# Newton iteration of the whitening matrix on 16 rows instead of 8, the output matrix scaled entry by entry on VectorE, and a new issue order

## The chip, the cores and the metric

One core of one Trainium2 chip runs the kernel. The metric is the device time of one execution in microseconds (us). The kernel before takes 429.58 us, the median of 3 runs (429.56 to 430.12).

## The reference: what is computed

`x` is (32, 128, 56, 56) in float32: 32 samples, 128 channels, 3136 pixels. The result is `x + zca(gn(x))`.

- `gn` normalises groups of 4 channels of one sample by their mean and variance (32 groups of 4 channels).
- `zca` takes 16 groups of 8 channels. Over all samples and pixels of a group it removes the channel means, forms the 8x8 covariance, adds 1e-4 to its diagonal, takes the inverse square root by an eigendecomposition, multiplies the 8 channels by it, and then by a weight and a bias of each channel.

```
cov = einsum('gim,gjm->gij', xg, xg) / M + EPS * eye(8)
e, v = eigh(cov);  proj = einsum('gik,gk,gjk->gij', v, rsqrt(e), v)
out = einsum('gij,gjm->gim', proj, xg) * weight + bias
return x + out
```

The eigendecomposition is replaced in the kernel by a polynomial iteration of 8 steps on 8x8 matrices.

## The kernel before

The work goes by the 16 channel groups `g`. One group (8 channels of 32 samples) is 256 rows of 3136 pixels: two tiles `s` of 128 partitions, each partition one channel of one sample. A ring of 7 groups lies in the on-chip memory (`ring`); SyncE issues the loads and stores, and a load waits for the store of the group seven before.

For each group these stages run:

- Statistics: DVE takes `bn_stats` of 16 chunks of 392 pixels (L341), aggregates them (`rows`, L347), PE averages over 4 channels (`mean_average`, `var_average`), DVE and ACT make the scale (`deviations`, `var_eps`, `stats_root`, `scales`).
- Normalise: 8 pieces of 768 or 832 pixels are normalised in place, 4 by POOL (L307) and 4 by ACT (L484).
- Gram matrix: each piece is split in a high (ACT, L496) and a low half (POOL, L315) of 16 bits, turned by DVE (L387) and multiplied by PE (`gram`, 98 products a group). DVE masks and sums the result (L392, L397).
- Solve: 21 hops. A hop is a few small products of PE (`hop`), read back by ACT or DVE (`read_hop`), then the next hop. MU and COV form the covariance from the Gram matrix and the means. Then the 8 steps: a hop M (hop 3, 5, ... 15; not in the first step) forms Z·Y and Y·Z, DVE makes the polynomial factor `pp` from them; a hop YUZ forms Y, its transpose U and Z, ACT copies the three back (8x24). T and V make a correction `res`; ROOT applies it and spreads the 8x8 root over 128 partitions; hop A builds the two 128x128 output matrices `a_t`: PE adds the identity and the product of the block matrix `pb` (DVE, L432) with a diagonal matrix `diag` (POOL, L324, with the row's normalisation and weight), and ACT copies them (128x256, L529).
- Apply and finish: 8 units of 2x392 pixels; PE multiplies by `a_t` (`apply`), ACT adds the shift and scales (L505). Then the store.

All products are recorded on one line of the helper, L546; the tiles tell them apart. A product in float32 shows as two records.

The order of the work is written out by hand: a period of 64 ticks for one group (L68 to L93). Each entry of the tables says at which tick of its group a piece is issued, so PE works in one period on the apply of group g-3, the solve of g-2 and g-1 and the Gram matrix of g-1 and g. Each engine issues strictly in that order, and a wait holds all that stands behind it. PE's order between two apply units is typically "YUZ hop, Gram piece, M hop, apply unit". The solve has two sets of buffers, for even and odd groups.

Of the kernel before, what the change touches and what calls it, by code (L numbers as in the profile page):

```python
# [57 lines left out]
HOP_YUZ = [2 * k + 2 for k in range(ITERS)]
# [1 line left out]
HOP_V, HOP_ROOT, HOP_A = HOP_T + 1, HOP_T + 2, HOP_T + 3  # L60
# [71 lines left out]
def zca_residual(nc: bass.Bass, x: bass.AP, weight: bass.AP, bias: bass.AP, const: bass.AP, out: bass.AP):  # L132
    with ExitStack() as ctx:
# [85 lines left out]
        s_mu = small(0, 17)  # L219
        s_cov = small(24, 32)  # L220
        s_my, s_mz, s_mm = small(32, 40), small(40, 48), small(32, 48)
        s_y, s_u, s_z, s_yuz = small(48, 56), small(56, 64), small(64, 72), small(48, 72)
        s_t = small(72, 80)
        s_v = small(80, 88)
        s_zx = small(96, 224)
        s_wmu = small(88, 89)
        s_root = small(224, 232, P)
        s_shift = small(232, 233, P)
        s_wb = ps_small[:, 0, 128:160]
# [438 lines left out]
```

## Time and profile before

| what | us |
|---|---|
| median of 3 runs | 429.58 |
| profiled execution: its time | 429.89 |
| its span (first to last instruction) | 428.10 |
| PE busy | 359.9 (84%) |
| ACT busy | 327.5 (77%) |
| POOL busy | 312.3 (73%) |
| DVE busy | 300.1 (70%) |
| granted TensorE clock | 0.994 of full speed |

Busy shares are over the whole span. It has a head without apply (to 78 us), a middle of equal periods of one group each, and a tail after the last loads are used up. The groups of rows below are taken from single periods, since the limits differ between head, middle and tail. Start-to-start times of consecutive rows of one engine tell what a piece costs that engine in its order; the duration in a row also holds the latency of the last instruction.

### The profile page before, as it was taken

How to read it: one execution, taken by the hardware profiler on the slowest of the kernel's cores; microseconds unless marked ns; L12 is line 12 of the kernel's file. 1: busy time of each engine (PE TensorE's matmuls, PEld its weight loads, DVE VectorE, ACT ScalarE, POOL GpSimd, SP SyncE). 2: the span in 40 equal slices, each digit the busy share in tenths (PEclk: the TensorE clock that was granted, in tenths of full speed). 3: DMA queues.
4: the chain of work that ended last, by engine and by line, in shares of the span. 5: the costliest groups of instructions: out<-in, count | busy, mean ns of one | idle time of the engine just before them, and what ended most of it. 6: DMA issues, size and time to landing. Idle time of an engine off the chain costs nothing.

```text
span 428.1 us, 10071 instructions
## 1 busy us (share of the span) xinstructions
PE 359.9 (84%) x3842; PEld 235.2 (55%) x3842; DVE 300.1 (70%) x851; ACT 327.5 (77%) x529; POOL 312.3 (73%) x228
## 2 busy tenths in 40 slices
PE   0114467999999999999999999999999999999892
PEld 0113356666565656565666666666666566655450
DVE  3678888878788787878788878887878774421000
ACT  1057675798989888898898989989898989944562
POOL 0079999797979889898979797979797989820000
PEclk9999999999999999999999999999999999999997
DMA  7999999458776786777877678776776999363657
GB/s 225 303 329 306 294 282 279 128 161 292 221 235 208 244 295 198 236 229 251 251 244 234 227 254 263 229 239 220 260 260 223 357 339 330 94 205 107 200 169 281
DMA packets 18896, 103.81 MB, mean 243 GB/s; under 512 B 6432, under 2 KB 6432, under 8 KB 14752
## 3 DMA queue, kind: packets, MB, share of 16 engines
q1 hardware_dynamic: 18848, 103.17, 75.3%
q8 instruction: 30, 0.49, 0.5%
q14 instruction: 18, 0.15, 0.1%
HBM read 51.77 MB, written 51.38 MB: 241 GB/s over the span
## 4 chain that ended last, share of the span: by engine, by line
PE 67%; ACT 11%; POOL 8%; issue 5%; DVE 4%; SPq 3%; DMA 1%
PE ps_apply L546 40%; PE ps_small L546 18%; PE ps_gram L546 7%; POOL hl_ring L315 6%; ACT ring L484 4%; ACT ring L505 3%; SPq L271 3%; POOL ring L307 2%; ACT hl_ring L496 2%; PE ps_stat L546 1%; DMA ring<-in_x_dram 1%; ACT yuz L515 1%; DVE pb L432 1%; DVE bn L341 1%; DVE t_ring L387 1%
## 5 line engine op out<-in xcount | busy, mean ns | idle before, releaser
L315 POOL TENSOR_TENSOR hl_ring<-ring,hl_ring 128x768 f16<-128x768 f32 (+1 forms) x128 | 236.5, 1863 | 21.3 <-ACT hl_ring L496 19.7
L546 PE MATMUL ps_apply<-ring,a_t 128*128 128x392 f32 x512 | 200.4, 517 | 0.0
L496 ACT CAST hl_ring<-ring 128x768 f16<-128x768 f32 (+1 forms) x128 | 136.1, 1066 | 11.2 <-POOL ring L307 9.3
L341 DVE BATCH_NORM_STATS2 bn<-ring 128x6 f32<-128x392 f32 x256 | 130.0, 540 | 10.5 <-DMA ring<-in_x_dram 10.5
L505 ACT ACTIVATE ring<-ps_apply,fin_add,scale 128x784 f32<-128x784 f32 x128 | 127.5, 996 | 9.7 <-PE ps_apply L546 8.0
L387 DVE STREAM_TRANSPOSE t_ring<-hl_ring 128x768 f32<-128x768 f32 (+1 forms) x128 | 124.4, 972 | 3.9 <-POOL hl_ring L315 3.9
L546 PEld LDWEIGHTS ps_apply<-ring,a_t 128*128 128x128 f32 x512 | 87.4, 190 | 42.6 <-ACT ring L505 2.7
L307 POOL TENSOR_SCALAR ring<-ring,y_mul,y_add 128x832 f32<-128x832 f32 x64 | 65.0, 1016 | 44.0 <-DVE dr L379 44.0
L546 PE MATMUL ps_gram<-t_ring 128*128 128x64 f16 x1568 | 71.8, 200 | 17.1 <-DVE t_ring L387 17.1
L546 PEld LDWEIGHTS ps_gram<-t_ring 128*128 128x128 f16 x1568 | 60.6, 102 | 26.3 <-DVE t_ring L387 18.7
L484 ACT ACTIVATE ring<-ring,y_add,y_mul 128x768 f32<-128x768 f32 x64 | 65.1, 1018 | 2.5 <-DVE y_add L377 2.5
L422 DVE SCALAR_TENSOR_TENSOR pp<-ps_small,cst 8x16 f32<-8x16 f32 x112 | 17.5, 156 | 67.5 <-PE ps_small L546 67.4
L515 ACT COPY yuz<-ps_small 8x24 f32<-8x24 f32 (+1 forms) x128 | 20.4, 159 | 38.0 <-PE ps_small L546 38.0
L546 PE MATMUL ps_small<-yuz 8*8 8x8 f32 x448 | 27.6, 166 | 6.6 <-ACT yuz L515 6.6
L546 PEld LDWEIGHTS ps_small<-yuz 8*8 8x8 f32 x448 | 16.0, 82 | 29.9 <-issue 17.8
L546 PE MATMUL ps_small<-yuz,pp 8*8 8x8 f32 x448 | 29.2, 165 | 0.0
L546 PEld LDWEIGHTS ps_small<-pp,yuz 8*8 8x8 f32 x224 | 11.5, 83 | 31.3 <-issue 25.1
L546 PE MATMUL ps_small<-pp,yuz 8*8 8x8 f32 x224 | 22.0, 168 | 2.9 <-DVE pp L422 2.8
L477 ACT ACTIVATE root<-ps_stat 128x2 f32<-128x2 f32 x16 | 2.8, 172 | 26.5 <-DVE ps_stat L362 26.5
L546 PEld LDWEIGHTS ps_small<-yuz,pp 8*8 8x8 f32 x448 | 18.3, 82 | 8.4 <-issue 8.4
L546 PE MATMUL ps_small<-wb,cst 8*128 8x32 f32 x2 | 0.6, 406 | 17.1 <-DMA wb<-in_L_conv_bias_dram 17.1
L546 PE MATMUL ps_small<-cst 128*128 128x128 f32 x64 | 14.6, 311 | 0.0
(64 smaller groups left out, 229.0 us busy)
## 6 DMA issues: line engine op xcount, KB each, us to landing
ring<-in_x_dram SPq DMA_DIRECT2D x256, 196.0 KB, 3.8
out_dram<-ring SPq DMA_DIRECT2D x128, 392.0 KB, 4.9
cst<-const_dram SPq DMA_DIRECT2D x1, 376.0 KB
wb<-in_L_conv_weight_dram SPq DMA_DIRECT2D x1, 0.5 KB
wb<-in_L_conv_bias_dram SPq DMA_DIRECT2D x1, 0.5 KB
```

The source lines that it names most:

```text
L271: sp.dma_start(ring[a::PAIRS, r, s, px], x_dram[g, s][:, a::PAIRS, px]).then_inc(x_landed[r][s][q], 16)
L307: nc.gpsimd.tensor_scalar(y, y, y_mul[:, i, s:s + 1], y_add[:, i, s:s + 1], ALU.mult, ALU.add).then_inc(y_pool_ready, 1)
L315: nc.gpsimd.tensor_tensor(hl[:, :, 0], ring[:, g % RING, s, px], hl[:, :, 1], ALU.subtract).then_inc(l_ready, 1)
L341: nc.vector.bn_stats(bn[:, g % 2, s, c, :], ring[:, g % RING, s, c * BN:(c + 1) * BN]).then_inc(bn_done, 1)
L387: nc.vector.transpose(words(t_ring[:, i % T_RING, 0:n]), words(hl_ring[:, i % HL_RING, 0:n])).then_inc(t_ready, 1)
L422: nc.vector.scalar_tensor_tensor(out=pp[:, e], in0=s_mm[e], scalar=POLY[it][1], in1=ai[:, 2 * CG * it:2 * CG * (it + 1)], op0=ALU.mult, op ...
L432: nc.vector.tensor_tensor(pb[:, e].rearrange("p (n c) -> p n c", c=CG), s_root[e].unsqueeze(1).broadcast_to([P, SAMPLES, CG]), k_("bmask") ...
L484: nc.scalar.activation(y, y, ACT.Identity, bias=y_add[:, i, s:s + 1], scale=y_mul[:, i, s:s + 1]).then_inc(y_act_ready, 1)
L496: nc.scalar.copy(hl_ring[:, i % HL_RING, 0:width(p), 1], ring[:, g % RING, s, px]).then_inc(h_ready, 1)
L505: nc.scalar.activation(ring[:, g % RING, s, px].rearrange("p (a b) -> p a b", a=2), ps_apply[:, i % 2 * 2:i % 2 * 2 + 2, 0:BANK], ACT.Iden ...
L515: nc.scalar.copy(dst, src).then_inc(solve_read[e], 1)
L546: return nc.tensor.matmul(out_, lhsT, rhs, start=start, stop=stop, skip_group_check=True)
```

## The change

The two 8x8 matrices of the iteration are kept as blocks of one 16x16 matrix in `wv` (W and its transpose V, with zero blocks), so that an M hop is one product on 16 rows for two on 8, and a step is two products for three. The zero and the doubled blocks come from wider COV products (6 products of 48 columns, for 3 of 8) and wider MU products (88 columns for 16). The output matrix is no longer built by PE: `bmask` times the 16 columns of `spread_in` (one 128x128 by 16 product in hop V) spreads the row scales; DVE multiplies 2x8 entries a row by the root, adds the identity entries and multiplies them out to 128x256 by the block mask. Hop A becomes hop SHIFT with one product; ACT's copy of `a_t` and POOL's `diag` go. The apply waits for `a_step`. The statistics take 14 chunks of 448 pixels. All order tables change. Unchanged parts are marked "...".

```diff
-BN = 392
+BN = 448
...
-BN_AT = [-64, -60, -59, -48, -48, -40, -39, -35, -31, -25, -20, -18, -17, -12, -10, -9]
-ROWS_AT = -4
-MEAN_PE_AT = 0
+BN_AT = [-64, -60, -56, -51, -44, -42, -37, -33, -31, -23, -19, -18, -18, -14]
+ROWS_AT = -5
+MEAN_PE_AT = 1
 DEV_AT = 2
-VAR_PE_AT = 5
-VAREPS_AT = 5
-ROOT_AT = 7
-SCALE_AT = 16
-Y_POOL = {0: 22, 2: 32, 4: 50, 6: 52}
-Y_ACT = {1: 21, 3: 38, 5: 51, 7: 66}
-H_AT = [21, 28, 37, 44, 48, 57, 68, 75]
-L_AT = [26, 32, 47, 50, 58, 70, 78, 86]
-T_AT = [35, 45, 51, 61, 67, 70, 84, 93]
-GRAM_AT = [40, 45, 57, 70, 71, 78, 85, 93]
-DIAG_AT = 118
+VAR_PE_AT = 4
+VAREPS_AT = 6
+ROOT_AT = 8
+SCALE_AT = 13
+Y_POOL = {0: 18, 2: 19, 4: 47, 6: 56}
+Y_ACT = {1: 28, 3: 38, 5: 56, 7: 70}
+H_AT = [20, 32, 40, 42, 44, 56, 71, 77]
+L_AT = [31, 42, 48, 49, 50, 69, 75, 82]
+T_AT = [36, 42, 50, 60, 70, 75, 83, 95]
+GRAM_AT = [41, 47, 56, 65, 72, 79, 87, 96]
 MASK_AT = 99
-SUM_AT = 100
-HOP_AT = [99, 103, 108, 111, 115, 120, 124, 128, 132, 136, 140, 144, 149, 152, 156, 160, 166, 168, 170, 176, 180]
-HOP_READ_AT = [102, 106, 110, 114, 118, 122, 126, 130, 134, 138, 141, 146, 150, 154, 158, 162, 166, 169, 174, 178,
-               185]
-APPLY_AT = [189, 196, 200, 212, 218, 227, 237, 245]
-FINISH_AT = [197, 200, 210, 220, 224, 236, 238, 257]
-STORE_AT = [222, 259]
+SUM_AT = 99
+HOP_AT = [95, 103, 108, 111, 115, 117, 124, 129, 132, 136, 140, 145, 151, 152, 156, 160, 166, 168, 170, 178, 185]
+HOP_READ_AT = [102, 106, 110, 114, 115, 122, 126, 130, 134, 138, 141, 146, 150, 154, 158, 162, 168, 169, 174, 179,
+               188]
+APPLY_AT = [189, 196, 206, 212, 219, 229, 236, 244]
+FINISH_AT = [197, 200, 207, 220, 223, 238, 241, 260]
+STORE_AT = [222, 262]
...
             def gram_sum(g):
+                nc.vector.tensor_tensor(spread_in[:, g % 2], id8w[:, g].unsqueeze(1).broadcast_to([P, TILES, CG]),
+                                        y_mul[:, g % STAT_RING].unsqueeze(2).broadcast_to([P, TILES, CG]), ALU.mult)
                 dve.wait_ge(gram_masked, g + 1)
-                nc.vector.tensor_reduce(g_red[:, g % 2], g_masked[:].rearrange("p (n i) -> p i n", i=CG),
-                                        AX.X, ALU.add).then_inc(gram_reduced, 1)
+                blocks = g_red[:, g % 2, 3 * CG:5 * CG].rearrange("p (b i) -> p b i", i=CG)
+                nc.vector.tensor_reduce(blocks, g_masked[:].rearrange("p (n i) -> p i n", i=CG).unsqueeze(
+                    1).broadcast_to([P, 2, CG, CG]), AX.X, ALU.add).then_inc(gram_reduced, 1)
...
                 if k == HOP_V:
                     dve.wait_ge(solve_mm[e], hop_done)
+                    nc.vector.tensor_copy(spread[:], s_spread[e].rearrange("p (s c) -> p s c", s=TILES)).then_inc(
+                        a_step, 1)
...
                 if k == HOP_ROOT:
                     dve.wait_ge(solve_mm[e], hop_done)
-                    nc.vector.tensor_copy(wmu[:, e], s_wmu[e])
-                    nc.vector.tensor_tensor(pb[:, e].rearrange("p (n c) -> p n c", c=CG),
-                                            s_root[e].unsqueeze(1).broadcast_to([P, SAMPLES, CG]),
-                                            k_("bmask").rearrange("p (n c) -> p n c", c=CG),
-                                            ALU.mult).then_inc(solve_read[e], 1)
-                if k == HOP_A:
-                    dve.wait_ge(solve_read[e], HOPS * (g // 2 + 1))
+                    dve.wait_ge(a_step, MATRIX_STEPS * g + 1)
+                    nc.vector.tensor_tensor(entries[:, 0], spread[:],
+                                            s_root[e].unsqueeze(1).broadcast_to([P, TILES, CG]),
+                                            ALU.mult).then_inc(a_step, 1)
+                    nc.vector.tensor_copy(wmu[:, e], s_wmu[e]).then_inc(solve_read[e], 1)
+                    dve.wait_ge(a_step, MATRIX_STEPS * g + 2)
+                    nc.vector.tensor_tensor(entries[:, 1], entries[:, 0],
+                                            k_("id8").unsqueeze(1).broadcast_to([P, TILES, CG]),
+                                            ALU.add).then_inc(a_step, 1)
+                    dve.wait_ge(a_step, MATRIX_STEPS * g + 3)
+                    nc.vector.tensor_tensor(a_t[:, e].rearrange("p s (n c) -> p s n c", c=CG),
+                                            entries[:, 1].unsqueeze(2).broadcast_to([P, TILES, SAMPLES, CG]),
+                                            k_("bmask").rearrange("p (n c) -> p n c", c=CG).unsqueeze(
+                                                1).broadcast_to([P, TILES, SAMPLES, CG]),
+                                            ALU.mult).then_inc(a_step, 1)
+                if k == HOP_SHIFT:
+                    dve.wait_ge(solve_mm[e], hop_done)
...
                 if u == 0:
-                    pe.wait_ge(solve_read[g % 2], HOPS * (g // 2 + 1))
+                    pe.wait_ge(a_step, MATRIX_STEPS * (g + 1))
...
                 if k == HOP_COV:
                     pe.wait_ge(gram_reduced, g + 1)
-                    product(s_cov[e], k_("sel"), g_red[:, e], True, False)
-                    product(s_cov[e], g_red[:, e], k_("sel"), False, False)
-                    ins = product(s_cov[e], mu[0:1, e, 0:CG], mu[0:1, e, CG:2 * CG], False, True)
+                    g_, m_, n_ = g_red[:, e], mu[0:1, e, 0:8 * CG], mu[0:1, e, 8 * CG:]
+                    for b in range(2):
+                        cols = slice(2 * CG * (1 - b), 2 * CG * (1 - b) + 6 * CG)
+                        rows = slice(2 * CG * (2 - b), 2 * CG * (3 - b))
+                        product(s_cov[e], sel[:, rows], g_[:, cols], b == 0, False)
+                        product(s_cov[e], g_[:, rows], sel[:, cols], False, False)
+                        ins = product(s_cov[e], n_[:, CG * (1 - b):CG * (3 - b)], m_[:, cols], False, b == 1)
                 if k in HOP_M[1:]:
-                    product(s_my[e], z, y)
-                    ins = product(s_mz[e], y, z)
-                if k in HOP_YUZ:
-                    if k != HOP_YUZ[-1]:
-                        product(s_y[e], u, p_)
-                        product(s_u[e], p_, u)
-                    ins = product(s_z[e], pt, k_("eye", CG) if k == HOP_YUZ[0] else z)
+                    ins = product(s_m[e], v, w)
+                if k in HOP_WV[:-1]:
+                    product(s_w[e], v, pp[:, e])
+                    ins = product(s_v_[e], pp[:, e], v)
+                if k == HOP_WV[-1]:
+                    ins = product(s_z[e], v[:, CG:], pp[:, e, 0:CG])
...
                 if k == HOP_V:
+                    product(s_spread[e], k_("bmask"), spread_in[:, e].rearrange("p s c -> p (s c)"))
                     product(s_v[e], z, tz[:, e])
...
-                if k == HOP_A:
-                    pe.wait_ge(diag_ready, TILES * (g + 1))
-                    product(s_shift[e], zx[:, e], wmu[:, e])
-                    for s in range(TILES):
-                        product(s_a[e][:, s * P:(s + 1) * P], k_("ident"), k_("ident"), True, False)
-                        ins = product(s_a[e][:, s * P:(s + 1) * P], pb[:, e], diag[:, e, s], False, True)
+                if k == HOP_SHIFT:
+                    ins = product(s_shift[e], zx[:, e], wmu[:, e])
```

In one period of 64 ticks the order of the pieces changes thus (read off the tables; g+0 is the group whose statistics are read in this period):

```
PE before: M3 mean W3 APPLY1 var gram3 gram4 M4 APPLY2 W4 gram5 M5 APPLY3 W5 gram6 M6 APPLY4 W6 gram7 M7 MU
           APPLY5 W7 COV T gram0 V W0 APPLY6 gram1 M1 ROOT W1 A APPLY7 M2 gram2 W2 APPLY0   (as the tables sort them)
PE after:  M3 mean gram3 W3 var APPLY1 M4 gram4 W4 APPLY2 gram5 M5 APPLY3 W5 gram6 M6 APPLY4 W6 MU M7 gram7
           APPLY5 W7 COV T gram0 V W0 APPLY6 M1 gram1 ROOT W1 APPLY7 M2 gram2 SHIFT W2 APPLY0
ACT after, from tick 28: fin3 y1 rdW6 fin4 high1 rdMU y3 rdW7 high2 rdT high3 high4 rdW0 rdV fin5 fin6 rdW1 y5 high5 rdW2
POOL after: low5 low6 y0 low7 y2 low0 low1 y4 low2 low3 low4 y6
```

(W is a YUZ hop before and a WV hop after; rd is the read of a hop, y, high and low the pieces of L484 or L307, L496 and L315, fin L505.)

## Rows read from the trace of the kernel before

**Rows 1.** Busy time by stretch: stretch, length, busy of PE, PEld, DVE, ACT, POOL, clock, DMA.
```profile
22.75:78.00 55.25, 29.53 (x391) 23.51 (x391) 46.90 (x117) 36.88 (x53) 53.32 (x38) 1.00 1.02 296
...
185.65:208.16 22.51, 21.73 (x240) 14.18 (x240) 18.58 (x54) 20.14 (x34) 19.53 (x15) 1.00 0.67 216
...
386.83:406.15 19.32, 17.11 (x109) 9.13 (x109) 1.69 (x10) 9.03 (x19) 0.00 (x0) 1.00 0.53 168
```

**Rows 2.** The chain that ended last, its shares of the span by engine.
```profile
PE 67%; ACT 11%; POOL 8%; issue 5%; DVE 4%; SPq 3%; DMA 1%
```

**Rows 3.** PE in one period: start, us, instruction, count, idle before and its releaser.
```profile
185.65 0.38 PE L546 MATMUL ps_small<-wmu,zx 8*128 8x1 f32 x2 [0.21 <-DVE pb L432]
185.95 0.49 PE L546 MATMUL ps_small<-cst 128*128 128x128 f32 x2
...
186.95 1.48 PE L546 MATMUL ps_apply<-ring,a_t 128*128 128x392 f32 x4
...
190.92 0.38 PE L546 MATMUL ps_stat<-mv,cst 128*128 128x2 f32 x2
191.25 0.20 PE L546 MATMUL ps_small<-pp,yuz 8*8 8x8 f32 x2
...
197.94 0.20 PE L546 MATMUL ps_small<-pp,yuz 8*8 8x8 f32 x2
...
198.17 0.53 PE L546 MATMUL ps_gram<-t_ring 128*128 128x64 f16 x12
198.99 0.25 PE L546 MATMUL ps_small<-yuz 8*8 8x8 f32 x4 [0.29 <-ACT yuz L515]
...
201.37 0.25 PE L546 MATMUL ps_small<-yuz 8*8 8x8 f32 x4
201.55 0.26 PE L546 MATMUL ps_small<-cst,dr 128*8 128x16 f32 x4
201.66 0.24 PE L546 MATMUL ps_small<-dr,cst 128*8 128x1 f32 x4
201.82 1.58 PE L546 MATMUL ps_apply<-ring,a_t 128*128 128x392 f32 x4
203.34 0.20 PE L546 MATMUL ps_small<-yuz,pp 8*8 8x8 f32 x2
203.47 0.20 PE L546 MATMUL ps_small<-g_red,cst 128*8 128x8 f32 x2
203.65 0.20 PE L546 MATMUL ps_small<-mu 1*8 1x8 f32 x2
203.78 0.20 PE L546 MATMUL ps_small<-yuz,cov 8*8 8x8 f32 x2
...
204.76 0.20 PE L546 MATMUL ps_small<-tz,yuz 8*8 8x8 f32 x2 [0.29 <-ACT tz L515]
```

**Rows 4.** Groups by form, whole span: count, busy us, mean ns, idle before.
```profile
L496 ACT CAST hl_ring<-ring 128x768 f16<-128x768 f32 x96 | 100.6, 1048 | 6.9 <-POOL ring L307 6.8
...
L324 POOL TENSOR_SCALAR diag<-cst,y_mul,wb 128x128 f32<-128x128 f32 x32 | 14.2, 455 | 0.0
...
L515 ACT COPY a_t<-ps_small 128x256 f32<-128x256 f32 x16 | 5.8, 360 | 4.0 <-PE ps_small L546 4.0
...
L432 DVE TENSOR_TENSOR pb<-ps_small,cst 128x128 f32<-128x128 f32 x16 | 4.3, 269 | 0.0
```

**Rows 5.** DVE in the same period: two steps of the scale, each waiting for the last.
```profile
195.25 0.17 DVE L375 RECIPROCAL y_mul<-scale 128x2 f32<-128x2 f32 x1
195.45 0.16 DVE L377 SCALAR_TENSOR_TENSOR y_add<-ps_stat,y_mul 128x2 f32<-128x2 f32 x1
```

**Rows 6.** POOL in the head: the first low part.
```profile
25.02 1.95 POOL L315 TENSOR_TENSOR hl_ring<-ring,hl_ring 128x832 f16<-128x832 f32 x1 [1.23 <-ACT hl_ring L496]
```

**Rows 7.** PE at the last group's root and last apply.
```profile
405.33 0.38 PE L546 MATMUL ps_small<-res,zx 8*128 8x8 f32 x2
...
407.45 12.21 PE L546 MATMUL ps_apply<-ring,a_t 128*128 128x392 f32 x36
```

More of the change, by code:

```diff
@@ L57 @@
 HOP_M = [None] + [2 * k + 1 for k in range(1, ITERS)]
[L58 removed]
+HOP_WV = [2 * k + 2 for k in range(ITERS)]
 HOP_T = 2 * ITERS + 1
[L60 removed]
+HOP_V, HOP_ROOT, HOP_SHIFT = HOP_T + 1, HOP_T + 2, HOP_T + 3
 HOPS = HOP_T + 4
+READS = HOPS - 1
+CW = 2 * CG
 ROWS, DEV, VAR, VAREPS, SCALED, Y_SET, STAT_OPS = 2, 3, 6, 7, 10, 12, 13
+MATRIX_STEPS = 4
 TICKS = 64
[L69 removed]
@@ L95 @@
 COLS = {}
 _at = 0
-for _name, _w in (("ident", P), ("avg", P), ("bmask", P), ("gmask", UNIT), ("sel", CG),
-                  ("e16", 2 * CG), ("expand", P), ("eps", CG), ("eye", CG), ("eye15", CG),
-                  ("ai", 2 * CG * ITERS)):
+for _name, _w in (("avg", P), ("bmask", P), ("gmask", UNIT), ("sel", 8 * CG), ("id8", CG),
+                  ("means", 11 * CG), ("expand", P), ("eps", CG), ("eye15", CG), ("wv0", 2 * CW),
+                  ("ai", CW * ITERS)):
     COLS[_name] = (_at, _at + _w)
@@ L124, in constants @@
     put("eps", eye * (ZCA_EPS / TRACE))
-    put("eye", eye)
     put("eye15", 1.5 * eye)
+    zero, eps = np.zeros((CG, CG)), eye * (ZCA_EPS / TRACE)
+    put("wv0", np.block([[zero, eps, zero, eye], [eye, zero, eps, zero]]))
     first = POLY[0][0] + POLY[0][1] * ZCA_EPS / TRACE
-    put("ai", np.concatenate([eye * a for a in [first] + [a for a, b in POLY[1:]] for _ in range(2)], 1))
+    put("ai", np.concatenate([np.eye(CW) * a for a in [first] + [a for a, b in POLY[1:]]], 1))
     return k
@@ L158, in zca_residual @@
         dr = sb("dr", [P, STAT_RING, TILES])
-        diag = sb("diag", [P, 2, TILES, P])
-        mu = sb("mu", [CG, 2, 2 * CG + 1])
+        id8w = sb("id8w", [P, GROUPS, CG])
+        spread_in = sb("spread_in", [P, 2, TILES, CG])
+        spread = sb("spread", [P, TILES, CG])
+        mu = sb("mu", [CG, 2, 11 * CG + 1])
         g_masked = sb("g_masked", [P, UNIT])
-        g_red = sb("g_red", [P, 2, CG])
+        g_red = sb("g_red", [P, 2, 8 * CG])
         cov = sb("cov", [CG, 2, CG])
-        pp = sb("pp", [CG, 2, 2 * CG])
-        yuz = sb("yuz", [CG, 2, 3 * CG])
+        pp = sb("pp", [CW, 2, CW])
+        wv = sb("wv", [CW, 2, 2 * CW])
+        zz = sb("zz", [CG, 2, CG])
         tz = sb("tz", [CG, 2, CG])
@@ L211, in k_ @@
             return cst[0:rows, lo:hi]
-        ai = k_("ai", CG)
+        ai = k_("ai", CW)
+        sel = k_("sel")
         def small(lo, hi, rows=CG):
             return [ps_small[0:rows, i, lo:hi] for i in range(2)]
[L219 to L229, printed above, removed]
+        s_mu = small(384, 473)
+        s_cov = small(24, 72, CW)
+        s_m = small(72, 88, CW)
+        s_w, s_v_, s_wv = small(88, 104, CW), small(104, 120, CW), small(88, 120, CW)
+        s_z = small(120, 128)
+        s_t = small(128, 136)
+        s_v = small(136, 144)
+        s_wmu = small(144, 145)
+        s_spread = small(160, 176, P)
+        s_root = small(176, 184, P)
+        s_shift = small(184, 185, P)
+        s_zx = small(256, 384)
+        s_wb = ps_small[:, 0, 480:512]
         s_mean = ps_stat[:, 0:2]
@@ L233, in zca_residual @@
         vareps = ps_stat[:, 6:8]
-        s_a = small(256, 512, P)
         def span(p):
@@ L527, in read_hop @@
                     copy(zx[:, e], s_zx[e])
-                if k == HOP_A:
-                    copy(a_t[:, e].rearrange("p s c -> p (s c)"), s_a[e])
             for t in ticks:
```

89 lines of the change are left out of this document (43 added, 46 removed).

## The prediction, made before the changed kernel was built or run

> **What bounds the kernel now.** I read the busy time by stretch first. In the middle each group takes 22.51 us; PE is busy for 21.73 of it, ACT for 20.14, POOL 19.53, DVE 18.58, DMA at two thirds of its time [rows 1]. The reader is to see that one engine is left with 0.78 us idle and the others with 2.4 to 3.9. The chain of waits agrees: PE holds 67% of it [rows 2]. The head is another thing: from 22.75 to 78 us POOL is busy for 53.32 of 55.25 us and PE for half, and DMA runs at its full share [rows 1]. In the tail PE is busy for 17.11 of 19.32 us, POOL and DVE nearly idle [rows 1]. So the sum goes by three stretches: POOL's work in the head, PE's in the middle, PE with the latency of the last solve in the tail. Then I read PE's order in one period for what a piece costs there, start to start, and for where its idle time stands [rows 3].
>
> **What PE loses.** Four records of 16 columns (two products) take 201.55 to 201.66, 0.11 us, so a small product costs 0.055. A YUZ hop (three products) takes 0.23 and an M hop (two) 0.18, 0.07 of the latter for the change to 128 rows behind it, which stays [rows 3]. Seven M hops and seven YUZ hops lose one product each: 14 x 0.055 = 0.77. A product of 16 rows and 16 columns has no row; the nearest, 128x8 by 16 columns, costs the same 0.055 as 8x8 by 8, so I take no surcharge (bounds 0 to 0.03 a product, 0.6 a group). Hop A's four big products take 185.95 to 186.95, 1.00 [rows 3]. Removed: 1.77 us a group.
>
> **What PE gains.** An apply unit of four records of 392 columns takes 1.52, thus 0.97 ns a column and record [rows 3].
> - MU: four records go from 16 to 88 columns, 0.085 each for 0.028: +0.23.
> - COV: it takes 203.47 to 203.78 today, 0.31: two products of 128 rows in 0.18, the change to one row in it, then 0.13 for the product of one row and the change away [rows 3]. After: 12 records of 48 columns at 0.047 are 0.56, with three changes of rows inside at 0.07 are 0.77: +0.46. If the columns cost nothing beyond 8, it is 0.62, +0.31; if each change drains for 0.13, +0.65.
> - V: `bmask` is a product like the mean average, 190.92 to 191.25, 0.33 [rows 3]. It stands behind hop V's wait, so nothing hides it. I take 0.30, bounds 0.15 and 0.33.
> Added: 0.99. Net per group: 0.78 less (bounds 0.3 and 1.25).
>
> Here a rule can be weighed. The small products show 0.0275 us a record whatever their 1 to 16 columns [rows 3]. The Trainium skill, TensorEngine Tiling (Array Packing), Instruction Overhead, says that a matmul of one column takes as long as one of 60; by it COV's 48 columns are free and its hop is +0.31, so the net is 0.93. The slope from 392 columns contradicts it in float32 (0.047 against 0.0275), and I keep the slope. The same page, Key Properties, says that a change of tiling mode drains the engine, which the 0.07 at each change of rows bears out; it speaks against the new COV, which alternates between 128 rows and one.
>
> **PE's waits.** Today it idles before hop V (0.29, for `tz`), M6 (0.29, for the copy of W5) and hop A (0.21, for `pb`) [rows 3]. After:
> - SHIFT stands behind APPLY7 and gram2 (2 us) instead of right behind W1, and its `wmu` is ready: -0.21.
> - V: ACT has a cast of 1.05 us (high2) between the copies for T and V, where it has a normalise of about 1.0 today [rows 4]. COV is 0.46 longer, but T starts from W7's copy, which sits behind y3. Same, between -0.2 and +0.3.
> - M6: fin2 and high0 now precede the copy of W5 with APPLY3 to hide them; -0.29 if ACT is on time, 0 if not. I take -0.1.
> - var no longer has APPLY1 before it, only gram3 and W3 (0.6 us), for a chain of four DVE steps behind bn0 and the read of M3: +0.2.
> Net: -0.1 (bounds -0.6 and +0.7). Period: 22.51 - 0.78 - 0.1 = 21.63.
>
> **Do the others fit into 21.6?** ACT loses the copy of `a_t`, 0.36 [rows 4], and gains 72 columns of `mu` and eight of W, under 0.1: 19.85, 92% . POOL loses two `diag` of 0.455 [rows 4]: 18.6. DVE: `pb` goes (0.27 in its row, 0.2 in its slot). The three entry steps wait for each other: dependent steps start 0.20 apart [rows 5], so two take 0.4 with the small `wmu` copy inside; then 256 elements a row: 0.27 for 128 [rows 4], against 0.16 for 2 [rows 5], is about 0.9 ns each, so 0.39. That is 0.8 for 0.27, +0.5. The copy of `spread` +0.1, `spread_in` +0.1 (in the wait for the mask), the reduce of twice the input +0.06, COV's reads +0.05; 14 chunks for 16 save two fixed costs, -0.12 (bounds -0.2 and 0). Together 19.3, 89%. All fit, but three engines at 89 to 96% that wait for each other at every hop leave little to give; I keep the period and put the risk in the rivals.
>
> The entries' chain from ROOT's end to the whole `a_t` is 0.2 + 0.8 + 0.1 = 1.1 us, beside APPLY7's 1.52, gram2, SHIFT and W2 (2.5 us): hidden. Without APPLY7 between, it would cost 0.2. The read of M2 queues behind it on DVE and W2 waits for that: M2 ends after APPLY7, so it is free by then. The stores and loads keep their queue; at 216 to 296 GB/s and a share of 0.67 in the middle [rows 1] a period 4% shorter doesn't reach the DMA's limit.
>
> **Head.** The constants grow by 32 KB, about 0.1 us at 296 GB/s [rows 1]; `read_weights` gets a waited step, +0.25; the last four chunks of the first group are each 56 longer, +0.1: the first normalise comes 0.4 later. Then POOL: the low part of the first piece waits 1.23 for ACT [rows 6]; in the new order y2 (1.0) stands in that gap: -1.0. One pair of `diag` stands in this stretch: -0.9. All of it counts only where POOL is the limit, and DVE's statistics of group 1 gate the second period. I take -1.5 of these 1.9, and -1.1 net (bounds -2.2 and +0.4).
>
> **Tail.** From the last ROOT (405.33) to PE's start on the old group's last unit (407.45) are 2.12 us, of them 0.82 to hop A and 1.30 in it [rows 7, 3]; the unit and the last group's eight follow. After: ROOT 0.32, the unit 1.52, SHIFT 0.3, then the eight. So 2.12 + 1.52 becomes 2.14: -1.5, of which 1.0 and 0.2 are in the period's count: -0.3 more.
>
> **The sum**, against the profiled execution (429.89, span 428.10, 1.79 around it). PE is the limit for the hops of some 14.5 groups: the hops of group 0 and half of those of group 1 lie under POOL's head. 14.5 x 0.88 = 12.8; head 1.1; tail 0.3: 14.2 less, 415.7. The median lies 0.3 below the profiled execution: 415.4.
>
> **Rivals.**
> - B, the waits come back: every hop hands over between PE and DVE or ACT, both now at 90%. DVE's idle goes from 3.9 to 2.3 us a period while it still has seven M reads for which it waits on PE. If each second one makes PE wait 0.1 to 0.2, 0.5 a group returns: 429.6 - 14.5 x 0.38 - 1.4 = 422.7. For it: PE already waits in three places. Against: seven of the eight M and W pairs have an apply unit of 1.52 us or a Gram piece between them.
> - C, slower: POOL's y4 becomes the limit of ACT. Its place on POOL is behind low7, y2, low0 and low1; ACT now issues high3 and high4 right behind T's copy, and the copies of W0 and V, fin5 and with it APPLY7 queue behind high4. Counted from POOL's y0 (after `scales`) y4 ends 1.05 + 1.85 + 1.0 + 1.95 + 1.85 + 1.05 = 8.75 us later, by my count 0.7 us before high4 wants it. It decides from 0.7 us of delay on; each further us is one of the period. At 1.6 us late the gain is gone; at 1.9 late the period is 22.8 and the time 429.6 + 14.5 x 0.3 - 1.4 = 432.5. For it: casts already wait for L307 in the head [rows 4]. Against: in the middle POOL has 3 us idle after the change.
> - D, more: 48 columns cost nothing (the rule above, 0.15), the spread product half hides (0.15), and the idle falls to 0.3 (0.4): 0.7 a group more, 405.2.
> - E, the 16-row products cost as much as two 8-row ones: M hops save nothing, 0.6 a group returned: 424.1.
>
> **How the numbers follow.** Forecast 0.58; B 0.17, C 0.07, D 0.13, E 0.05. The likeliest gives 415.4. The range takes D to two thirds and B and E whole: 408 to 424.5; outside lie C and the far end of D. Within 0.2% (0.9 us, about what a measurement can tell from no change) needs 13 us of losses to hit a point: 0.03, from C's mild form. Slower 0.06, faster 0.91.
>
> **What would show it.** The busy time by stretch: a period of 21.6 with PE at about 20.9. PE's order: M to the next apply 0.12, W hops 0.17, COV 0.75 to 0.8, SHIFT 0.3, no product on `ident`. Idle before V, none before SHIFT, a new 0.2 before var. ACT at 19.85, POOL 18.6, DVE 19.3. The forecast is wrong if the period stays above 22 (B: idle in many small pieces on PE; C: ACT idle for POOL's L307), if an M hop costs 0.18 still (E), or if it falls to 21 (D).

## The result: 0.4% faster where 3.3% was forecast

The changed kernel takes 428.04 us (median of 20 runs, 425.18 to 429.78) against 429.74 for the kernel before (20 runs); the ratio is 0.9956 with a 95% interval of 0.9939 to 0.9972. I had said 415.4 and 408.0 to 424.5. The profiled execution took 428.58 us with a span of 426.8, against 429.89 for the one before. The DVE steps that complete the output matrix (`a_t` here, `pb` before) say where the two part: the first starts at 74.06 for 71.53 and the second at 99.07 for 95.30, so the head lost 3.8 us; the last starts at 405.83 in both. What the periods and the tail's intervals saved only made up for the head, and the 1.3 us gained lie behind the last matrix.

The busy time of one period of the changed kernel (same columns as [rows 1]):
```profile
191.16:213.56 22.40, 21.52 (x214) 13.49 (x213) 21.02 (x56) 20.22 (x32) 18.79 (x13) 1.00 0.70 220
```
The period is 22.40 for 22.51, where 21.63 was forecast. POOL is where I put it (18.79 for 18.6). DVE is not: 21.02, forecast 19.3. It now is nearly as busy as PE (21.52). The groups by line and by form of the changed kernel say which step holds the 1.7 us:
```profile
L445 DVE TENSOR_TENSOR a_t<-entries,cst 128x256 f32<-128x256 f32 x16 | 29.7, 1854 | 0.6
L405 DVE TENSOR_REDUCE g_red<-g_masked 128x16 f32<-128x128 f32 x16 | 6.2, 385 | 0.0
L441 DVE TENSOR_TENSOR entries<-entries,cst 128x16 f32<-128x16 f32 x16 | 4.9, 307 | 0.0
```
The multiplication to 128x256 takes 1.85 us in the mean, where I had 0.39. Its line alone, with the shortest, the median and the longest of the 16 in ns, and the second last of them:
```profile
L445 DVE TENSOR_TENSOR a_t<-entries,cst x16: 424/2126/2132, 74.1 to 405.8; 128x256 f32<-128x256 f32 x16
...
388.10 0.42 DVE L445 TENSOR_TENSOR a_t<-entries,cst 128x256 f32<-128x256 f32 x1
```
The shortest, 0.42, are the last two, at 388.10 and 405.83, where POOL has no work left (its last instruction ends at 378.65). The other 14 have POOL beside them: the first took 1.17 beside a normalise of POOL's, the rest 2.12 to 2.13 beside a low part. DVE in one period of the changed kernel (start, us, instruction):
```profile
210.63 0.15 DVE L436 TENSOR_TENSOR entries<-spread,ps_small 128x16 f32<-128x16 f32 x1
210.70 0.13 DVE L439 COPY wmu<-ps_small 8x1 f32<-8x1 f32 x1
210.81 0.18 DVE L441 TENSOR_TENSOR entries<-entries,cst 128x16 f32<-128x16 f32 x1
211.03 2.13 DVE L445 TENSOR_TENSOR a_t<-entries,cst 128x256 f32<-128x256 f32 x1
213.09 0.15 DVE L424 SCALAR_TENSOR_TENSOR pp<-ps_small,cst 16x16 f32<-16x16 f32 x1
```
and POOL and PE beside it:
```profile
210.93 1.95 POOL L330 TENSOR_TENSOR hl_ring<-ring,hl_ring 128x832 f16<-128x832 f32 x1
212.87 1.15 POOL L322 TENSOR_SCALAR ring<-ring,y_mul,y_add 128x768 f32<-128x768 f32 x1
...
212.23 0.38 PE L564 MATMUL ps_small<-wmu,zx 8*128 8x1 f32 x2
213.30 0.21 PE L564 MATMUL ps_small<-pp,wv 16*16 16x16 f32 x2 [0.69 <-DVE pp L424]
```
POOL's low part starts 0.10 us ahead of the multiplication and ends at 212.88; the multiplication ends 0.28 us after that. The read of M2 is queued behind it on DVE, W2 waits for that read, and PE stands for 0.69 us in front of W2. In the first group POOL's normalise ends at 74.95 and the multiplication at 75.23, again 0.28 behind it. The rows fit an instruction that sat until POOL's was done, but so far this is a reading of one trace.

### The profile page after: what moved, and what is told of

It reads as the page before. It is cut to its first block, busy times and chain, and to the rows that moved or that the text cites. A ratio compares the mean times of both kernels' runs of the same rounds, so it can differ in the third digit from the quotient of the medians.

```text
span 426.8 us, 9162 instructions
## 1 busy us (share of the span) xinstructions
PE 359.5 (84%) x3394; PEld 226.6 (53%) x3394; DVE 337.5 (79%) x885; ACT 327.4 (77%) x513; POOL 300.3 (70%) x196
## 4 chain that ended last, share of the span: by engine, by line
PE 47%; POOL 19%; DVE 14%; ACT 8%; issue 6%; SPq 3%; DMA 1%; DVEq 0%
PE ps_apply L564 32%; POOL hl_ring L330 15%; PE ps_small L564 7%; PE ps_gram L564 5%; DVE a_t L445 5%; POOL ring L322 5%; ACT hl_ring L516 4%; ACT ring L525 3%; SPq L286 3%; PE ps_stat L564 3%; DVE bn L346 3%; DMA ring<-in_x_dram 1%; DVE t_ring L392 1%; DVE entries L441 1%; DVE var L362 1%
## 5 line engine op out<-in xcount | busy, mean ns | idle before, releaser
L346 DVE BATCH_NORM_STATS2 bn<-ring 128x6 f32<-128x448 f32 x224 | 128.7, 595 | 9.8 <-DMA ring<-in_x_dram 9.8
L322 POOL TENSOR_SCALAR ring<-ring,y_mul,y_add 128x832 f32<-128x832 f32 x64 | 66.8, 1044 | 25.8 <-DVE dr L384 25.1
L535 ACT COPY wv<-ps_small 16x32 f32<-16x32 f32 x112 | 18.9, 169 | 33.0 <-PE ps_small L564 33.0
L424 DVE SCALAR_TENSOR_TENSOR pp<-ps_small,cst 16x16 f32<-16x16 f32 x112 | 17.8, 159 | 33.4 <-PE ps_small L564 32.1
L564 PE MATMUL ps_small<-pp,wv 16*16 16x16 f32 (+1 forms) x256 | 26.7, 177 | 12.5 <-DVE pp L424 12.5
L564 PEld LDWEIGHTS ps_small<-pp,wv 16*16 16x16 f32 (+1 forms) x256 | 14.7, 90 | 42.4 <-issue 25.1
L564 PEld LDWEIGHTS ps_small<-wv 16*16 16x16 f32 x224 | 12.0, 90 | 40.2 <-issue 26.8
L445 DVE TENSOR_TENSOR a_t<-entries,cst 128x256 f32<-128x256 f32 x16 | 29.7, 1854 | 0.6
L564 PE MATMUL ps_small<-wv 16*16 16x16 f32 x224 | 23.7, 179 | 3.3 <-ACT wv L535 3.3
L564 PE MATMUL ps_small<-wv,pp 16*16 16x16 f32 x224 | 22.1, 172 | 0.0
L564 PEld LDWEIGHTS ps_small<-wv,pp 16*16 16x16 f32 x224 | 12.8, 89 | 0.0
```

The lines of the kernel that those rows point to most:

```text
L322: nc.gpsimd.tensor_scalar(y, y, y_mul[:, i, s:s + 1], y_add[:, i, s:s + 1], ALU.mult, ALU.add).then_inc(y_pool_ready, 1)
L346: nc.vector.bn_stats(bn[:, g % 2, s, c, :], ring[:, g % RING, s, c * BN:(c + 1) * BN]).then_inc(bn_done, 1)
L424: nc.vector.scalar_tensor_tensor(out=pp[:, e], in0=s_m[e], scalar=POLY[it][1], in1=ai[:, CW * it:CW * (it + 1)], op0=ALU.mult, op1=ALU.add ...
L445: nc.vector.tensor_tensor(a_t[:, e].rearrange("p s (n c) -> p s n c", c=CG), entries[:, 1].unsqueeze(2).broadcast_to([P, TILES, SAMPLES, CG]),
L535: nc.scalar.copy(dst, src).then_inc(solve_read[e], 1)
L564: return nc.tensor.matmul(out_, lhsT, rhs, start=start, stop=stop, skip_group_check=True)
```

## The experiments

Each run below was timed beside the kernel before on the same chip. "Period" is the distance between two starts of the step that makes the output matrix, from the trace, in the middle of the kernel: 22.51 before, 22.40 after the change.

**e1_psum_entries.** The step is slow by its surroundings or by its own pattern?
```diff
-        entries = sb("entries", [P, 2, TILES, CG])
...
+        entries = ps_stat[:, 16:48].rearrange("p (k s c) -> p k s c", k=2, s=TILES)
```


> The changed kernel, with one edit: the buffer `entries` lies in PSUM (columns 16 to 47 of ps_stat) instead of SBUF, so that neither the add of the identity entries nor the multiplication to 128x256 has two SBUF inputs. Same shapes, same number of instructions, same order. Theory T1 (a VectorE instruction that reads two tensors in SBUF waits for the POOL instruction that runs): the 128x256 step takes 0.4 us in every group (median 2.13 before the edit, 0.42 in the last group, where POOL is done), PE no longer idles before the W hop behind SHIFT, the period falls from 22.40 to about 21.7 and the time to about 417. Rival T2 (the step is slow by its own pattern of broadcasts): it stays near 1.9 and the time at 428. Rival T3 (PE's own work sets the period, the step is beside it): the step gets short and the time stays within 1 us of 428.

416.68 us, ratio 0.9669 (0.9642 to 0.9695). The line of the step, and the busy time of one period (columns as above):
```profile
L445 DVE TENSOR_TENSOR a_t<-ps_stat,cst x16: 424/424/424, 72.1 to 391.5; 128x256 f32<-128x256 f32 x16
```
```profile
202.86:224.48 21.62, 21.44 (x213) 13.49 (x213) 19.56 (x56) 20.24 (x33) 18.62 (x13) 1.00 0.79 259
```
DVE and POOL at the same step, and PE around SHIFT, in this kernel:
```profile
202.86 0.42 DVE L445 TENSOR_TENSOR a_t<-ps_stat,cst 128x256 f32<-128x256 f32 x1
...
200.97 3.73 POOL L330 TENSOR_TENSOR hl_ring<-ring,hl_ring 128x768 f16<-128x768 f32 x2
...
204.03 0.38 PE L564 MATMUL ps_small<-wmu,zx 8*128 8x1 f32 x2
204.34 0.21 PE L564 MATMUL ps_small<-pp,wv 16*16 16x16 f32 x2
```
All 16 take 0.424 with the same shapes and the same pattern of broadcasts; only the place of one input differs. The edit moves both halves of `entries`, so the add before it is freed too; in the middle that add took 0.18 before and after. POOL's two low parts (200.97 to 204.70) run right through the step. T2 (the step's own pattern) falls, and so does T3 (PE's work sets the period whatever DVE does). The 0.69 before W2 is gone and the period is 21.62. Of the 14.4 us between the two profiled executions (428.58, 414.23), 2.0 lie ahead of the first matrix (its add of the identity entries alone took 1.66 us for 0.17 and ended at 74.02, as POOL's low part ended), 2.35 in the first interval, 8.5 in eleven equal periods and the rest behind them.

The Trainium skill, SBUF — State Buffer, SBUF: two separate sides, says this: DVE and POOL share one pair of ports, whoever starts first holds it for its whole instruction, and a DVE instruction with two SBUF inputs needs it against a POOL instruction that reads SBUF. Every row above agrees: the step is late with two SBUF inputs and POOL busy, on time with one input in PSUM, and on time at 388.10 and 405.83, where POOL is done. The page bore on this change and I had not weighed it.

**b_lock.** The same in the kernel before, whose `pb` reads PSUM and SBUF:
```diff
...
+                    nc.vector.tensor_copy(root_sb[:], s_root[e]).then_inc(pb_ready, 1)
                     nc.vector.tensor_copy(wmu[:, e], s_wmu[e])
+                    dve.wait_ge(pb_ready, g + 1)
                     nc.vector.tensor_tensor(pb[:, e].rearrange("p (n c) -> p n c", c=CG),
-                                            s_root[e].unsqueeze(1).broadcast_to([P, SAMPLES, CG]),
+                                            root_sb[:].unsqueeze(1).broadcast_to([P, SAMPLES, CG]),
```


> The kernel before with the 8x8 root first copied from PSUM to SBUF by DVE, so that the multiplication by the block mask (`pb`, 128x128) has two SBUF inputs. Work added: one copy and one wait, about 0.3 us on the way to hop A. Theory T1: `pb` takes 0.27 us in the kernel before and here up to 2.1, until the end of POOL's low part that runs beside it, about 0.9 later than before on average; PE waits for it at hop A in each period, so the period grows by about 0.9 and the time to 440 to 450. Rival T2: `pb` stays at 0.27 to 0.3 and the time grows by 3 to 5 us, to 433 to 435.

437.81 us, ratio 1.0182 (1.0163 to 1.0201), period 23.00. The line of `pb`, and POOL, DVE and PE in one period:
```profile
L435 DVE TENSOR_TENSOR pb<-root_sb,cst x16: 292/630/1382, 72.4 to 413.7; 128x128 f32<-128x128 f32 x16
```
```profile
256.33 1.82 POOL L316 TENSOR_TENSOR hl_ring<-ring,hl_ring 128x768 f16<-128x768 f32 x1
257.67 0.63 DVE L435 TENSOR_TENSOR pb<-root_sb,cst 128x128 f32<-128x128 f32 x1
258.13 1.02 POOL L308 TENSOR_SCALAR ring<-ring,y_mul,y_add 128x768 f32<-128x768 f32 x1
258.35 0.38 PE L549 MATMUL ps_small<-wmu,zx 8*128 8x1 f32 x2 [0.69 <-DVE pb L435]
```
`pb` took 0.27 [rows 4]; here it ends 0.15 after POOL's low part, and PE waits 0.69 for 0.21 [rows 3]. The step's duration is T1's: 0.63, where T2 had it stay at 0.27 to 0.3, and 0.29 in the last two groups, where POOL is done. The time is neither theory's (T1 440 to 450, T2 433 to 435): `pb` falls late in POOL's instruction here and loses 0.36, not 0.9. The added copy and wait are in the 0.49 a period too, so this run alone proves less than the last one.

**m_only, b_order, e1_oldorder.** What are the parts worth? m_only has the old iteration, the new matrix (entries in PSUM) and the new order; b_order is the kernel before with the new order and chunks; e1_oldorder is e1_psum_entries with the old ones.
```diff
# m_only against e1_psum_entries, hop M
-                    ins = product(s_m[e], v, w)
+                    product(s_my[e], z, y)
+                    ins = product(s_mz[e], y, z)
...
# b_order; e1_oldorder is the reverse of it on the changed kernel
-HOP_AT = [99, 103, 108, 111, 115, 120, 124, 128, 132, 136, 140, 144, 149, 152, 156, 160, 166, 168, 170, 176, 180]
+HOP_AT = [95, 103, 108, 111, 115, 117, 124, 129, 132, 136, 140, 145, 151, 152, 156, 160, 166, 168, 170, 178, 185]
```


> The old iteration on 8 rows (five products a step, narrow MU and COV) with the new output matrix (entries in PSUM as in e1_psum_entries), the new order and 14 chunks of 448. Against e1_psum_entries it differs by the iteration alone. By PE's rows of the two kernels the 16-row iteration saves 0.04 us in each of 14 hops (0.56 a group) and costs 0.21 in MU and 0.52 in COV (0.73): theory S says that it loses 0.17 a group, so that this kernel is 2 to 3 us faster than e1_psum_entries, about 415. The rival is the step of my prediction, that the iteration saves 0.77 for 0.69: within 1 us or slower than e1_psum_entries. If waits and not PE's work set the period, both have the same time.

> The kernel before with only the new order tables and the chunks of 448: the matrix is built by PE as before (diag at tick 118, hop A at tick 185), the iteration has 8 rows. PE's work is that of before, 21.5 us a period without waits. If the order is worth something by itself the time is below 429.7 by up to 5; if it only fits the new work, PE waits more and the time is 430 to 437. Taken from this, m_only tells what the new matrix is worth: theory S expects m_only 9 to 12 us below it (1.00 less 0.33 of PE a group, and the wait for `pb`).

> e1_psum_entries with the order tables and the 16 chunks of 392 of the kernel before (SHIFT at hop A's tick 180). Tells what the new order is worth with the new work, as b_order told it for the old work (+0.68 us a period). In the old order SHIFT stands right behind W1, about 1 us before DVE has `wmu`, and APPLY7 behind it: I expect a wait of 0.3 there, none of 0.7 at T or V, a period of 21.8 to 22.2 and a time of 419 to 425. If the order is indifferent: 417 within 1.5.

| kernel | iteration | matrix | order | time, us | ratio (95%) | period at full clock |
|---|---|---|---|---|---|---|
| before | 8 rows | PE | old | 430.0 | 1 | 22.51 |
| b_order | 8 rows | PE | new | 439.30 | 1.0218 (1.0196 to 1.0239) | 23.19 |
| m_only | 8 rows | DVE, PSUM | new | 438.76 | 1.0224 (1.0185 to 1.0264) | 22.00 |
| e1_psum_entries | 16 rows | DVE, PSUM | new | 416.68 | 0.9669 (0.9642 to 0.9695) | 21.62 |
| e1_oldorder | 16 rows | DVE, PSUM | old | 444.61 | 1.0324 (1.0293 to 1.0356) | 22.92 |

The three expected times missed (415, 430 to 437, 419 to 425). The new matrix is the part that pays: with the new order and the old iteration it takes the period from 23.19 to 22.00, 1.19 less. The order fits the work and has no value of its own: it costs 0.68 a period with the old work and saves 1.30 with the new. e1_oldorder's time is also 28 us above that of e1_psum_entries, more than its period explains (some 14 x 1.3 = 18): its trace has four periods of 24.3 to 25.2, where the granted clock fell as described below for m_only. Theory S (PE's work decides between the two iterations) falls too: the 16-row one is 0.38 a period faster though PE has about 0.2 more to do. PE's rows show why. W7 to V took 1.75 in e1_psum_entries (starts at 218.27 and 220.02) and 1.80 in m_only (222.92 to 224.72), where COV is half as long and PE waits twice for 0.3. Outside that stretch the 16-row iteration saves 14 x 0.04 and loses 0.21 in MU: 0.35, near the 0.38 seen. COV's length is free.

m_only's time is more than its period says, by 17 us against m_fill below. Its first three equal periods, from 94 to 160 us, take 22.00 at a granted clock of 1.00; all nine that follow in the middle take 22.9 to 25.6. One stretch of its PE rows there, and its busy time around it (the number behind the five engines is the granted clock):
```profile
222.92 0.20 PE L555 MATMUL ps_small<-yuz,pp 8*8 8x8 f32 x2
...
223.73 0.20 PE L555 MATMUL ps_small<-yuz,cov 8*8 8x8 f32 x2 [0.30 <-ACT yuz L526]
...
224.72 0.40 PE L555 MATMUL ps_small<-spread_in,cst 128*128 128x16 f32 x2 [0.30 <-ACT tz L526]
...
225.54 2.21 PE L555 MATMUL ps_apply<-ring,a_t 128*128 128x392 f32 x4
...
229.49 2.98 PE L555 MATMUL ps_apply<-ring,a_t 128*128 128x392 f32 x4
```
```profile
220.00:240.00 20.00, 19.36 (x189) 11.89 (x188) 15.20 (x45) 16.07 (x28) 13.85 (x9) 0.83 0.74 241
```
The apply units behind the stretch of small products and waits take 2.2 and 2.98 us instead of 1.58: TensorE has gone from 2.4 to 1.2 GHz. Over the whole span the granted clock is 0.946. Since the same stretch left it at 1.00 in the first periods, the stretch alone doesn't decide it; what else does is open.

**m_fill.** Is it the sparse stretch? PE gets more to do in it:
```diff
+                if k in (HOP_T, HOP_V):
+                    product(ps_stat[:, 64:192], k_("bmask"), k_("avg"))
```


> m_only with two added products of PE (128x128 by 128 columns, into a part of PSUM that nobody reads) in each group, ahead of the waits of hops T and V, where PE sat idle for 0.3 us each. m_only ran 22.00 us a period while the granted clock was 1.00, and 23.0 to 25.6 from 180 us on, where the clock fell to 1.2 GHz at the apply units right behind the stretch COV, T, V. Theory C (that sparse stretch makes the clock fall): with the stretch filled the granted clock stays at 1.00 throughout, the period stays at 22.0 to 22.2 and the time falls from 438.8 to 422 to 425, although PE has more to do. Rival (the clock falls for another reason, or the added work only costs): 439 or more.

421.13 us, ratio 0.9785 (0.9764 to 0.9806), period 22.00 through the middle. The two added products and the busy time:
```profile
221.52 0.49 PE L555 MATMUL ps_stat<-cst 128*128 128x128 f32 x2
...
222.47 0.46 PE L555 MATMUL ps_stat<-cst 128*128 128x128 f32 x2
...
220.00:240.00 20.00, 19.96 (x207) 12.77 (x206) 17.40 (x52) 18.58 (x30) 16.98 (x12) 1.00 0.71 243
```
Two useless products a group make the kernel 17.6 us faster (438.76 to 421.13), and the granted clock over the span is 0.995. Theory C (the clock fell because of that sparse stretch) holds, in a kernel where the products land in time that PE would have waited.

**e1_cov, e1_cov_swap, e1_act, e1_best.** What limits e1_psum_entries? COV's products in another order, then ACT's order around V, then a narrower MU:
```diff
# e1_cov: the two products of one row behind the four of 128 rows
# e1_cov_swap
-H_AT = [20, 32, 40, 42, 44, 56, 71, 77]
+H_AT = [20, 32, 41, 42, 44, 56, 71, 77]
# e1_act
+H_AT = [20, 32, 41, 42, 47, 56, 71, 77]
# e1_best: e1_act, and MU with 32 columns
...
-                        product(s_mu[e][:, 0:11 * CG], d[:, s:s + 1].broadcast_to([P, CG]), k_("means"),
+                        product(s_mu[e][:, 0:4 * CG], d[:, s:s + 1].broadcast_to([P, CG]), k_("means"),
...
```


> e1_psum_entries with one edit: in hop COV the four products on 128 rows come first and the two products of one row last, so that PE changes between 128 rows and one twice less. COV took 0.82 us there (218.40 to 219.22); I expect about 0.66. Theory W (PE's waits, not its work, are what a shorter COV runs into): hop V started 1.75 us after W7 with the wide COV and 1.80 us after it in m_only, whose COV is half as long, because ACT has W7's copy, a 1.05 us cast and T's copy to do between; then the start of V stays and the time is that of e1_psum_entries within 1 us. Rival (PE's work sets the period): 15 x 0.16 = 2.4 us less.

> e1_cov with one more edit: the cast of piece 2 on ACT stands behind the read of hop T instead of ahead of it (tick 41 for 40). By theory W hop V can start about 0.9 us earlier than 1.75 after W7, as soon as gram0 is done: PE's idle of 0.2 before V goes and the 0.16 of COV counts: 0.3 to 0.35 a group, 5 us less than e1_psum_entries, about 412. Against it: ACT waits 0.35 for T with nothing else to do, and if ACT (20.2 of 21.6 us busy) is as close to the limit as PE, nothing is gained.

> e1_cov_swap with one more edit: the cast of piece 4 on ACT moves from tick 44 to 47, behind the reads of W0 and V and one finish. In e1_cov_swap hop V started 1.28 us after W7 instead of 1.75, but M1 then waited 0.5 for the copy of W0, which stood behind three casts: the period was 21.69. Theory A (ACT's order around V is the next limit after DVE's step): with the cast out of the way M1's wait goes, 0.35 to 0.5 a group, the period is 21.2 to 21.35 and the time 409 to 412. Rival P (POOL and the Gram pieces get piece 4 later and the wait comes back there): 415 or more.

> e1_act with a narrower MU: the means go through PE as 32 columns and not 88, and ACT's copy puts the blocks at their places between zeros that are set once. MU took 0.48 us (216.41 to 216.89 in e1_cov_swap); expected 0.28. If PE's work is the limit after e1_act: 0.2 a group, 3 us below e1_act, 406 to 409. If waits are: no change. The clock may answer to less work on PE, as in m_only, but MU is not in the sparse stretch: I expect it at 1.00.

| kernel | time, us | ratio (95%) | period |
|---|---|---|---|
| e1_cov | 416.40 | 0.9670 (0.9627 to 0.9712) | 21.61 |
| e1_cov_swap | 416.99 | 0.9709 (0.9675 to 0.9743) | 21.69 |
| e1_act | 415.22 | 0.9637 (0.9604 to 0.9671) | 21.24 |
| e1_best | 416.07 | 0.9639 (0.9596 to 0.9683) | 21.24 |

A shorter COV (0.62 us for 0.82) gives nothing, as theory W says: PE now waits 0.3 before V. The swap, expected to give 5 us, gave none: it let V start 1.28 after W7, but M1 then waited for the copy of W0, 0.49 (PE of e1_cov_swap, which also shows what 48 columns cost):
```profile
201.31 0.21 PE L564 MATMUL ps_small<-wv 16*16 16x16 f32 x2 [0.49 <-ACT wv L535]
...
219.02 0.26 PE L564 MATMUL ps_small<-g_red,cst 128*16 128x48 f32 x2
219.11 0.25 PE L564 MATMUL ps_small<-cst,g_red 128*16 128x48 f32 x2
219.20 0.25 PE L564 MATMUL ps_small<-g_red,cst 128*16 128x48 f32 x2
219.28 0.25 PE L564 MATMUL ps_small<-cst,g_red 128*16 128x48 f32 x2
```
With the cast out of the way the period fell by 0.45, to the 21.24 that theory A gave, but the time by 1.8 only, to 415.2 for the expected 409 to 412. The narrower MU left the period where it was, so PE's work was not the limit. The trace of e1_act has two periods of 24.8 and 25.1. DVE and PE at their start:
```profile
321.36 1.15 DVE L346 BATCH_NORM_STATS2 bn<-ring 128x6 f32<-128x448 f32 x2 [2.76 <-DMA ring<-in_x_dram]
```
```profile
322.63 0.20 PE L564 MATMUL ps_small<-pp,wv 16*8 16x8 f32 x2 [1.46 <-DVE pp L424]
...
325.78 2.98 PE L564 MATMUL ps_apply<-ring,a_t 128*128 128x392 f32 x4
```
A late load starves DVE, PE stands, and the clock falls behind it. All four kernels of this table have it: between 100 and 420 us DVE waits for a load for 1.6, 1.1, 3.1 and 5.0 us in their traces, and not at all in those of the kernel before, the changed one and e1_psum_entries. So their times say less than their periods, which are read ahead of it. SyncE's rows of e1_act (issue of the loads and stores) say why it is late:
```profile
302.98 5.13 SPq L286 DMA_DIRECT2D ring<-in_x_dram  x8
308.15 3.53 SPq L293 DMA_DIRECT2D out_dram<-ring  x4
315.71 5.03 SPq L286 DMA_DIRECT2D ring<-in_x_dram  x8
```
One tile takes 12.7 us, loads, store and the landing that the next load waits for; two tiles are 25 us, more than a period. The lead of seven groups is used up. SyncE in the kernel before:
```profile
203.16 5.71 SPq L271 DMA_DIRECT2D ring<-in_x_dram  x8
...
216.36 5.03 SPq L271 DMA_DIRECT2D ring<-in_x_dram  x8
```
A tile took it 13.2 us there, so two tiles took longer than its period of 22.51 as well; its last load was issued, at 323.6, before the lead was used up.

**e1_act_load, e1_best_load.** The load moved behind the other tile's store:
```diff
-LOAD_AT = [STORE_AT[s] + 24 - RING * TICKS for s in range(TILES)]
+LOAD_AT = [STORE_AT[s] + 44 - RING * TICKS for s in range(TILES)]
```


> e1_act with one edit: each load stands 44 ticks behind the store that frees its place instead of 24, so that SyncE issues the other tile's store between the two. In e1_act SyncE needs 13 us for one tile (8 loads 5.0, 4 stores 3.7, and the landing of the store it waits for), 26 us for a group of 21.24, so the loads fall behind by some 5 us a group until DVE starves (2.76 us at 321) and PE's clock falls for the next period (24.8 and 25.1 us instead of 21.24). Theory L (SyncE's order uses up the lead): without the blocking wait no starving, no fall of the clock, the period stays at 21.24 to the end and the time falls from 415.2 to 407.5 to 409.5, with runs close together. Rival (HBM or the DMA engines are the limit): loads are as late as before, 414 to 416.

> e1_act_load with the narrower MU (32 columns for 88). e1_best had the same period as e1_act (21.24), so PE's 0.2 a group did not count there: ACT's and DVE's chain through W7, T, V and W0 sets it. I expect the time of e1_act_load within 1 us. If PE's work counts, 3 us less. If the clock answers to the smaller work, more.

410.07 us, ratio 0.9553 (0.9532 to 0.9573), and 409.48, ratio 0.9523 (0.9495 to 0.9551), period 21.24 in both. What SyncE waited for, e1_act first and then e1_act_load:
```profile
SPq L286 <- DMA out_dram<-ring: 73.4, 18, 5.0
```
```profile
SPq L293 <- ACT ring L525: 96.9, 24, 9.7
```
Theory L (SyncE's order used up the lead) holds, though e1_act_load is 0.6 above the 407.5 to 409.5 expected; no trace of the two has DVE waiting for a load between 100 and 420 us, so the DMA engines were not the limit. The narrow MU is within the noise, as expected. These two beat both kernels, by 4.5 to 4.8% against the kernel before and 4.2 to 4.3% against the changed one (410.07 and 409.48 for 428.04, timed on different occasions, each beside the same kernel before).

## Why the prediction was wrong

The step that failed stands under "Do the others fit": the multiplication to 128x256 was priced at 0.39 from `pb`, 0.27 for 128 elements. That row reads one input from PSUM [rows 4]; the new step reads both from SBUF, and then it took what was left of POOL's instruction plus 0.28, up to 2.13. The add of the identity entries was priced from [rows 5], whose second step has an input in PSUM too; it also reads two in SBUF, but in the middle it took 0.18 and was late in two groups only (1.66 and 0.70). "The entries' chain ... 1.1 us: hidden" and "M2 ends after APPLY7, so it is free by then" fell with it: from ROOT's end (209.99 in the changed kernel) to the whole matrix (213.16) it took 3.2, and 1.5 in e1_psum_entries. None of the rivals was this one. C had POOL as the cause, but through ACT. In size the result lies between B (422.7) and C (432.5), for another reason than either.

Point by point, against e1_psum_entries, where that step alone is put right (416.7 measured, 415.4 forecast, period 21.62 for 21.63):
- M and W hops: a product fewer saved 0.04, not 0.055: 0.56 a group for 0.77. Hop A's 1.00 went as said.
- MU +0.21 (forecast 0.23), COV 0.82 us in length, +0.51 (0.46), the spread product 0.32 (0.30). A record of 48 columns costs 0.043 (six of them from 219.02 to 219.28 in e1_cov_swap) against 0.0275 for 16 [rows 3]: the slope held, and the Trainium skill's rule on 60 columns (TensorEngine Tiling (Array Packing), Instruction Overhead) does not hold here in float32. A change of rows inside COV cost 0.10 for 0.07: e1_cov takes out two of three, and COV falls from 0.82 to 0.62. That this is the drain named in the prediction no run shows. Net of these pieces 0.52 for 0.78.
- PE's busy time in a period fell less still, from 21.73 to 21.44, 0.29, and not to the 20.9 that I gave as a sign. The eight apply units take most of the rest, by the order around them: one costs 1.42 from start to start with a Gram piece or `var` behind it (191.47 to 192.89) and about 1.51 with a hop. The kernel before has two of the first kind in a period and a third of 1.41 behind hop A, e1_psum_entries has one (209.77 to 211.19).
- PE's idle time fell from 0.78 to 0.18, 0.60 for the 0.1 forecast; the wait at M6, of which I had 0.1 go, went whole. So the period came out right by luck, by two errors of 0.5 that cancel. I had argued as if PE's work added up; e1_cov, e1_best and m_only show that around COV it doesn't.
- DVE's steps otherwise: 19.56 in e1_psum_entries for 19.3; the 128x256 step 0.424 for 0.39. ACT 20.24 for 19.85: the wider copies (`wv` 0.169 for 0.160, `mu` 0.210 for 0.150) cost 0.12 a group for the under 0.1 that I gave them, and the rest of the 0.4 is not explained.
- Head: I had 1.1 us gained. e1_psum_entries has its first matrix at 72.11, the kernel before its first `pb` at 71.53; no gain is seen, and why is open. In the changed kernel 1.95 more were lost ahead of it, 1.48 of them in the add that waited for POOL.
- SHIFT without a wait, the chain hidden, loads not in the way: right in e1_psum_entries. Not foreseen at all: how near late loads are once the period falls to 21.6 and below, and how near a fall of the clock is in m_only and e1_oldorder.

## What to carry to other kernels

Price a VectorE step by a row with its inputs in the same memories: two inputs in SBUF beside a busy GpSimd cost the rest of GpSimd's instruction (up to 1.7 us here), one of them in PSUM costs nothing extra. Where an engine waits anyway, work on it cost nothing here (COV, MU) and even paid 17.6 us in m_fill, where the clock held; so sum up waits and work by stretch, not over the period. After a gain look at what had slack only because the kernel was slower: here the issue order of the loads.

## What the runs showed of the hardware that I had not expected

- A DVE instruction with two SBUF inputs: 0.424 us with POOL done, 2.13 at worst behind a POOL instruction of 1.95; with one input in PSUM 0.424 in all 16 groups (e1_psum_entries). POOL's next normalise (128x768) took 1.15 to 1.17 behind such a step, against 0.97 to 0.99 otherwise.
- The granted clock fell to 1.2 GHz behind 2.6 us of small products and one Gram piece with two waits of 0.3 (222.92 to 225.54 in m_only), in every period from 160 us on though in none before, and stayed at 2.4 with a product of 0.4 us put before each of these waits (m_fill); apply units took 2.98 instead of 1.58. It also fell behind a stall of 1.46 followed by one of 0.44 (e1_act). What the chip looks at was not measured.
